# Causal mask added on VectorE inside the row minimum of negated scores, with re-divided score chunks and a split routing chain

## What was changed

The scores are computed negated: the query's norm weight and bias are multiplied by `-D**-0.5` in place of `D**-0.5`. The mask matmul is gone. On the last chunk of a row VectorE runs one `tensor_tensor_reduce` that adds a mask tile (positive, up to 512 columns wide, zeros before the last 128), writes the sum back to PSUM and takes the row minimum; the other chunks take a plain minimum. The exponential is taken with `scale=-1`. A row whose last chunk would be 128 columns wide (after 512) is divided so that it ends in 256 and 384. The routing chain becomes steps that the scheduler places singly, in rows of its own in place of the probability, gate and output buffers, and the waits on these go; logits are turned for each quarter of the rows. The weight split is in two parts, q/k/v and gate, with semaphores of their own. The tables `BEGIN` and `DUE` are other numbers (not shown).

```diff
 def chunks_of(t):
     width = (t + 1) * P
-    return [min(CHUNK, width - c) for c in range(0, width, CHUNK)]
+    widths = [min(CHUNK, width - c) for c in range(0, width, CHUNK)]
+    return widths[:-2] + [2 * P, 3 * P] if len(widths) > 1 and widths[-1] == P else widths
...
-                    pool.tensor_scalar(ln_w[:, 0, :], ln_w[:, 0, :], D ** -0.5, None, ALU.mult).then_inc(pool_consts, 1)
+                    pool.tensor_scalar(ln_w[:, 0, :], ln_w[:, 0, :], -(D ** -0.5), None, ALU.mult).then_inc(pool_consts, 1)
...
-                    diagonal = c == len(chunks_of(t)) - 1
-                    ins = three(bank("scores", g, t, h, c)[:, 0:width], [(qT_hi[:, heads], qT_lo[:, heads])],
-                                [(kT_hi[:, keys], kT_lo[:, keys])], stop=not diagonal)
-                    if diagonal:
-                        w.wait_ge(consts_cast, 4)
-                        ins = pe.matmul(bank("scores", g, t, h, c)[:, width - P:width], ident_b[:], mask_b[:],
-                                        start=False, stop=True)
-                    ins.then_inc(filled, 1)
+                    three(bank("scores", g, t, h, c)[:, 0:width], [(qT_hi[:, heads], qT_lo[:, heads])],
+                          [(kT_hi[:, keys], kT_lo[:, keys])]).then_inc(filled, 1)
...
-                    if n == 1:
-                        dve.tensor_reduce(nm, scores, AX.X, ALU.max, negate=True).then_inc(neg_max_done, 1)
+                    to = nm if n == 1 else neg_chunk_max[:, u, h % 2, c:c + 1]
+                    if c == n - 1:
+                        w.wait_ge(consts_in, 48)
+                        w.wait_ge(pool_consts, 4)
+                        ins = dve.tensor_tensor_reduce(scores, scores, mask[:, CHUNK - width:CHUNK], 1.0, -MASKED,
+                                                       ALU.add, ALU.min, to)
                     else:
+                        ins = dve.tensor_reduce(to, scores, AX.X, ALU.min)
+                    ins.then_inc(neg_max_done if n == 1 else chunk_min_done, 1)
...
-                                   bank("scores", g, t, h, c)[:, 0:width], ACT.Exp, bias=neg_max[:, u, h % 2:h % 2 + 1],
+                                   bank("scores", g, t, h, c)[:, 0:width], ACT.Exp, bias=neg_max[:, u, h % 2:h % 2 + 1], scale=-1.0,
...
-                    act.activation(w_hi[:, c, :], raw, ACT.Copy).then_inc(w_hi_done, 1)
+                    act.activation(w_hi[:, c, 0:GATE_AT], raw[:, 0:GATE_AT], ACT.Copy).then_inc(wq_hi_done, 1)
...
+                    act.activation(w_hi[:, c, GATE_AT:WCOLS], raw[:, GATE_AT:WCOLS], ACT.Copy).then_inc(wg_hi_done, 1)
...
-                    if (g, t, h, c) == (0, 8, 2, 0):
-
-                        w.wait_ge(routing, routing_total)
```

More of the change, by code:

```diff
@@ L57 @@
 WCOLS = 2 * QW + 2 * D
+GATE_AT = QW + 2 * D
 EG = E // KV
@@ L63 @@
 NSLOT = S * 2 // SLOT + E - 1
+ROUTE_DIFF, ROUTE_SEL, ROUTE_POS, ROUTE_PLACE, ROUTE_EXPERT, ROUTE_STEPS = 12, 16, 22, 27, 30, 34
+SCRATCH_TILE = 12
 SCATTER_AT, SCATTER_EVERY = 20, 3
@@ L73 @@
             "scores": "exp", "H": "hid_lo", "Y": "y_take", "XS": "xs_lo", "XT": "xT_lo", "L": "logit_copy",
-            "LT": "route_a", "RANK": "route_c"}
+            "LT": "route", "RANK": "pos"}
+SCORE_US = {128: 0.289, 256: 0.36, 384: 0.53, 512: 0.693}
 BYTES_US, LANDING = 330.0, 2.0
@@ L79, with chunk_start, chunk_at @@
 HANDOVER = {"pe": (0.0, 0.2), "act": (0.28, 0.15), "dve": (0.2, 0.13), "pool": (0.3, 0.16), "sp": (0.2, 0.2)}
-BEGIN = [31.0, 35.87, 39.38, 44.76, 50.46, 60.0, 57.39, 64.88, 73.6, 79.05, 83.36, 92.74, 102.49, 111.92,
[10 rows of a table removed]
[L93 to L97, removed]
+BEGIN = [26.59, 41.38, 29.62, 36.09, 25.65, 50.81, 47.59, 46.92, 64.18, 72.49, 75.23, 89.37, 102.35, 116.24,
[10 rows of a table added]
+DUE = {"qkv": -43.81, "rope": -12.53, "turn": -314.72, "v_lo": -91.35, "gate": 7.24, "inv": -214.95,
+       "turn_gate": 4.73, "og": 4.02, "out": 10.53, "out_add": 1.16, "scores": -12.47, "max": -5.95,
+       "exp": 18.26, "prob_step": 1.95, "pv": 7.99, "p_hi": -283.79, "p_lo": -1.72, "moe": 348.73,
+       "moe_step": 36.0, "moe_evict": -19.57, "route": 89.48, "x1": 11.16, "x2": 38.95, "x3": 39.51,
+       "logits": -17.39, "gate_w": -102.68, "scatter": 143.34, "next_w": -59.05, "wo": 575.69, "comb": 73.3,
+       "window": 0.02}
 def chunks_of(t):
     width = (t + 1) * P
-    return [min(CHUNK, width - c) for c in range(0, width, CHUNK)]
+    widths = [min(CHUNK, width - c) for c in range(0, width, CHUNK)]
+    return widths[:-2] + [2 * P, 3 * P] if len(widths) > 1 and widths[-1] == P else widths
+def chunk_start(t, c):
+    return sum(chunks_of(t)[:c])
+def chunk_at(t, tile):
+    return min(c for c, w in enumerate(chunks_of(t)) if tile * P < chunk_start(t, c) + w)
 def due_times():
@@ L173, in program_steps @@
[L173 to L176, removed]
+            add("pe XT", ("XT", i), 0.44 if q else 1.06, [("norm", q), ("ident_load",)], quarter[q] + 2)
+            add("act XT", ("xT_hi", i), 0.48, [("XT", i)], quarter[q] + 2)
+            add("dve XT", ("xT_lo", i), 0.6, [("xT_hi", i)], quarter[q] + 2)
@@ new lines, in program_steps @@
+        add("pe L", ("L", q), 1.4, [("xT_lo", 2 * q + 1), ("wr_lo",)], quarter[q] + DUE["logits"])
+        add("act L", ("logit_copy", q), 0.48, [("L", q), ("LT", q - 1) if q else None], quarter[q] + DUE["logits"])
+        add("pe L", ("LT", q), 0.25, [("logit_copy", q)], quarter[q] + DUE["logits"] + 1)
+        add("dve logit", ("route", q), 0.2, [("LT", q)], quarter[q] + DUE["logits"] + 1)
+    for k in range(4, ROUTE_STEPS):
+        step = ("pos",) if k == ROUTE_POS else ("route", k)
+        add("dve route", step, 0.43, [("route", 3) if k == 4 else None, ("const_load",) if k == 4 else None,
+                                      ("RANK",) if k == ROUTE_SEL + 1 else None,
+                                      ("pair_exp",) if k == ROUTE_EXPERT + 1 else None], DUE["route"] + k)
+        if k == ROUTE_DIFF:
+            add("act route", ("pair_exp",), 0.25, [step], DUE["route"] + k)
+        if k == ROUTE_SEL:
+            add("pe rank", ("RANK",), 1.9, [step, ("pool_consts",)], DUE["route"] + k)
@@ L188, in program_steps @@
             if g:
[L189 removed]
+                add("sp w", ("w_load", g, c), 0.45, [("wq_lo", g, c - 1), ("wg_lo", g, c - 1)] if c else [("wo_lo", g - 1)], at - 8, 640)
             add("dve w", ("centre", g, c), 2.0, [("w_load", g, c)], at if g else 0.5)
[L191 to L193 removed]
+            add("act w", ("wq_hi", g, c), 0.74, [("centre", g, c)] + [(kind, g - 1, T - 1) for kind in ("Q", "KV") if g],
+                at if g else 0)
+            add("dve w", ("wq_lo", g, c), 0.87, [("wq_hi", g, c)], at if g else 0.5)
+            later = at + DUE["gate_w"] if g else 3.0
+            add("act wg", ("wg_hi", g, c), 0.52, [("w_load", g, c), ("G", g - 1, T - 1) if g else None], later)
+            add("dve wg", ("wg_lo", g, c), 0.6, [("wg_hi", g, c)], later)
         if g:
[L195 removed]
+            add("sp w", ("wo_load", g), 0.45, [("wq_lo", g, CT - 1), ("wg_lo", g, CT - 1)], begin[g, 0, 0], 512)
         else:
[L197 removed]
+            add("sp", ("wo_load", 0), 0.5, [("wq_lo", 0, 0), ("wg_lo", 0, 0)], 0, 512)
         at = begin[g, 0, 0] + DUE["wo"]
@@ L256, in program_steps @@
                     free = old(t1, "turn_probs", p, (t1[1] + 2) // 2 - 1) if t1 else None
-                    late = [("route_c",)] if (g, t, p) == (0, 8, 1) else [("LT",)] if (g, t, p) == (0, 4, 1) else []
                     add("act S", ("exp", g, t, h, c), 0.24 + w / 1200,
-                        [("max", g, t, h, len(chunks_of(t)) - 1), free, old(t2, "inv")] + late, b + DUE["exp"])
+                        [("max", g, t, h, len(chunks_of(t)) - 1), free, old(t2, "inv")], b + DUE["exp"])
             for p in range(HG // 2):
@@ L266, in program_steps @@
                     old_p = [prob_steps[n - k] if n >= k else None for k in (2, 3)]
-                    exps = [("exp", g, t, 2 * p + hh, min(2 * i + 1, t) // 4) for hh in range(2)]
+                    exps = [("exp", g, t, 2 * p + hh, chunk_at(t, min(2 * i + 1, t))) for hh in range(2)]
                     add("pe PT", ("turn_probs", g, t, p, i), 0.218 * two,
@@ L412, in wait_ge, with build @@
             self.engine.wait_ge(sem, count)
-def build(nc, x, w_in, w_o, q_w, q_b, k_w, k_b, w_router, w_fc, w_proj, cos_sin, ident, mask, route_const, out):
+def build(nc, x, w_in, w_o, q_w, q_b, k_w, k_b, w_router, w_fc, w_proj, cos_sin, ident, mask_in, route_const, out):
     order, bank_of, prior, _ = plan_program()
@@ L439, in build @@
         kT_hi = sb("kT_hi", [P, S], F32R)
+        with nc.sbuf_tensor("logit_rows", [P, S], F32) as logit_rows:
+            pass
         kT_lo = sb("kT_lo", [P, S], F32R)
+        with nc.sbuf_tensor("routing_rows", [P, T, D], F32) as routing_rows:
+            pass
         v_hi = sb("v_hi", [P, T, D], F32R)
+        with nc.sbuf_tensor("routing_rest", [P, T * D], F32) as routing_rest:
+            pass
```

(143 more changed lines are left out.)

144 lines of the change are left out of this document (43 added, 101 removed), and 20 rows, old and new, of the table BEGIN.

## The computation

```python
xn = layernorm(x)
q, gate, k, v = split(xn @ w_qkv.T)              # 16 heads q and gate, 4 heads k and v, D = 128
q, k = rope(layernorm(q, ...)), rope(layernorm(k, ...))
scores = einsum("bhqd,bhkd->bhqk", q, k) / sqrt(D)
scores = where(causal, scores, -inf)
out = softmax(scores) @ v
att = (out * sigmoid(gate)) @ w_o.T
# mixture of 8 experts on the same xn: the two best of xn @ w_router, softmax of the pair as shares
ffn = sum over the 2 chosen experts: share * (relu(xn @ w_fc[e]) ** 2 @ w_proj[e])
x = x + att + ffn
```

## The kernel as it stood

| what | value |
|---|---|
| median of 3 runs (range) | 1586.48 us (1585.17 to 1588.71) |
| the profiled execution's own time | 1587.55 us |
| its span | 1585.7 us |
| granted TensorE clock, mean of the span | 0.995 |
| PE busy | 1537.5 us (97%) |
| DVE busy | 1317.3 us (83%) |
| ACT busy | 1162.2 us (73%) |
| PE busy in 0-20, 20-40, 40-60, 60-80, 80-120 us | 4.71, 17.31, 13.97, 17.14, 38.37 us |
| granted clock in those five stretches | 1.00, 1.00, 0.74, 0.91, 1.00 |
| PE / DVE busy in 200-300 us | 100.00 / 80.55 us |
| PE / DVE busy in 1170-1500 us | 325.92 / 286.88 us |
| chain that ended last, by engine | PE 83%, DVE 10%, ACT 3% |
| mean of one `kT_lo,qT_hi` matmul of 512, 384, 256, 128 columns | 393, 338, 284, 278 ns |
| mask matmuls (L1291) | 256 |

### Profiler output for the unedited kernel

One profiled execution on the slowest core, in us unless ns is written; L12 is line 12 of the kernel. 1 busy time (PEld: TensorE's weight loads), 2 busy tenths in 40 slices (PEclk: granted clock), 3 DMA queues, 4 the chain that ended last, 5 costly groups with the idle time before them and its releaser, 6 DMA issues.

```text
span 1585.7 us, 30241 instructions
## 1 busy us (share of the span) xinstructions
PE 1537.5 (97%) x10845; PEld 1384.2 (87%) x10845; DVE 1317.3 (83%) x2872; ACT 1162.2 (73%) x3007; POOL 520.6 (33%) x725
## 2 busy tenths in 40 slices
PE   5799999999999999999999999999999999999998
PEld 3688998998889898899898989999998899889888
DVE  7888887787898887788789888778768989888885
ACT  3577777777787777776778877777777877777775
POOL 4544443321453321122035332113104644343200
PEclk9899999999999999999999999999999999999999
DMA  3310000010211001111021001110111000101100
GB/s 116 125 39 21 22 24 19 21 47 20 81 33 31 9 23 29 50 46 28 19 74 33 18 25 29 31 49 28 36 41 61 26 18 11 31 24 45 31 7 8
DMA packets 46646, 56.67 MB, mean 36 GB/s; under 512 B 4576, under 2 KB 43232, under 8 KB 46304
## 3 DMA queue, kind: packets, MB, share of 16 engines
q1 hardware_dynamic: 43424, 46.34, 9.6%
q0 software_dynamic: 3072, 8.39, 1.7%
HBM read 42.40 MB, written 18.35 MB: 38 GB/s over the span
## 4 chain that ended last, share of the span: by engine, by line
PE 83%; DVE 10%; ACT 3%; issue 1%; DMA 1%; SPq 0%; POOL 0%; DVEq 0%; ACTq 0%; POOLq 0%
PE bank L1224 44%; PE o_bank L1224 22%; PE pt_bank L1304 13%; DVE pT_lo L1155 2%; PE bank L1276 2%; PE bank L1325 1%; DVE t_same L1115 1%; DVE neg_chunk_max L1143 1%; PE bank L1291 1%; DVE t_same L1111 1%; ACT probs L884 1%; DMA probs<-in_route_const 1%; PE bank L1340 0%; DVE sumsq L1083 0%; ACT pT_hi L903 0%
## 5 line engine op out<-in xcount | busy, mean ns | idle before, releaser
L884 ACT ACTIVATE probs<-bank,neg_max 128x512 f32<-128x512 f32 (+3 forms) x640 | 400.0, 633 | 91.8 <-DVE neg_max L1148 78.0
L1155 DVE TENSOR_TENSOR pT_lo<-pt_bank,pT_hi 128x512 fp32r<-128x512 f32 (+1 forms) x576 | 371.3, 654 | 101.2 <-ACT pT_hi L903 97.7
L903 ACT ACTIVATE pT_hi<-pt_bank 128x512 fp32r<-128x512 f32 (+1 forms) x576 | 328.5, 580 | 136.6 <-PE pt_bank L1304 88.6
L1143 DVE TENSOR_REDUCE neg_chunk_max<-bank 128x1 f32<-128x512 f32 (+3 forms) x576 | 344.4, 616 | 75.0 <-PE bank L1224 59.6
L1224 PE MATMUL o_bank<-pT_hi,v_hi 128*128 128x256 f32 x1088 | 338.5, 311 | 2.3 <-ACT oT L915 1.4
L1304 PE MATMUL pt_bank<-ident_f,probs 128*128 128x128 f32 x2176 | 319.2, 274 | 10.7 <-ACT probs L884 7.6
L756 POOL TENSOR_TENSOR t_swap<-qk_raw,table_swap 128x256 f32<-128x256 f32 (+1 forms) x256 | 132.5, 548 | 573.0 <-ACT t_same L845 572.3
L1224 PE MATMUL o_bank<-pT_hi,v_lo 128*128 128x256 f32 x1088 | 307.0, 282 | 0.0
L1224 PE MATMUL o_bank<-pT_lo,v_hi 128*128 128x256 f32 x1088 | 306.5, 282 | 0.0
L1304 PEld LDWEIGHTS pt_bank<-ident_f,probs 128*128 128x128 f32 x2176 | 249.9, 141 | 33.2 <-ACT probs L884 10.1
L1224 PE MATMUL bank<-kT_hi,qT_hi 128*128 128x512 f32 (+3 forms) x640 | 249.1, 389 | 1.8 <-ACT gate L857 1.2
(11 more groups left out here) (168 smaller groups left out, 2925.7 us busy)
## 6 DMA issues: line engine op xcount, KB each, us to landing
rows<-xs SPq DMA_DIRECT2D x23, 256.0 KB, 2.7
expert_raw<-in_w_fc SPq DMA_DIRECT2D x23, 256.0 KB, 3.0
expert_raw<-in_w_proj SPq DMA_DIRECT2D x23, 256.0 KB, 2.7
yb<-rows SPq DMA_DIRECT2D x23, 256.0 KB, 2.1
xs<-in_x SPq DMA_DIRECT2D x11, 512.0 KB, 4.7
w_raw<-in_w_in SPq DMA_DIRECT2D x7, 640.0 KB, 4.1
angles<-in_cos_sin SPq DMA_DIRECT2D x64, 64.0 KB, 1.8
acc<-in_x SPq DMA_DIRECT2D x4, 512.0 KB, 8.4
```

What stands on the lines that cost most here:

```text
L884: act.activation(probs[:, u, h % 2, c * CHUNK:c * CHUNK + width], bank("scores", g, t, h, c)[:, 0:width], ACT.Exp, bias=neg_max[:, u, h % ...
L903: act.activation(pT_hi[:, n % PT_RING, 0:width], pt_bank[n % 2][:, 0:width], ACT.Copy)\
L1143: dve.tensor_reduce(neg_chunk_max[:, u, h % 2, c:c + 1], scores, AX.X, ALU.max, negate=True)\
L1155: dve.tensor_tensor(pT_lo[:, n % PT_RING, 0:width], pt_bank[n % 2][:, 0:width], pT_hi[:, n % PT_RING, 0:width].bitcast(F32), ALU.subtract) ...
```

## A guess before measuring

TensorE was taken to bound the kernel nearly everywhere; mask 25, widths 7 and start 5 less 10 us of returning waits gave 27 us, so 1586 becomes 1560 us, range 1542 to 1580.

## On the chip

The edit saved 1.7% of the run time.

| | before | after |
|---|---|---|
| median of 4 runs (range) | 1587.56 us (1585.17 to 1588.71) | 1559.71 us (1559.23 to 1560.47) |
| ratio, 95% interval | | 0.9831 (0.9815 to 0.9846) |
| the profiled execution's own time / span | 1587.55 / 1585.7 us | 1559.9 / 1558.1 us |
| PE busy | 1537.5 us | 1508.6 us |
| DVE busy | 1317.3 us | 1323.2 us |

The account below looks back on a forecast made before the run.

Parts of the forecast that it names:

- what returns as waits: On VectorE, busier with the fused instruction: waits that return there take back 10 us of the gain.
- what the rest of the change gives: In the first 120 us: earlier q weights and a routing chain no longer blocking attention may give back 5 us.
- TensorE is the bound nearly everywhere: Whole kernel: TensorE is busy 97% of the span, so a step taken off is worth its full time there.
- The mask takes 0.06 to 0.13 us: On TensorE: 0.13 us with the score matmul behind, 0.06 before a transpose; 256 at mean 0.10 give 25 us.
- The fused instruction takes 0.1 us more: On VectorE: write-back and accumulator read add an estimated 0.1 us to a plain reduction, 26 us in all.
- the 90% forecast for VectorE: From 1170 to 1500 us, where VectorE has 287 of 330 us, its busy share rises to about 90%.
- The danger of two passes: Fused instruction takes 0.4 us more each, 100 us on VectorE, which paces late tiles; near 1600 us; slower: chance 0.10.
- The widths give 7 us: 3 tiles of each group, 48 rows: 256 + 384 for 512 + 128 saves 49 ns for each of 3 matmuls.
- The start gives 5 us: First 120 us, TensorE idle about 28 us: earlier q weights and unblocking routing may give back 5 us.
- The clock: TensorE's clock falls to 0.74 from 40 to 60 us; noted with no size of its own.

## Looking back

### Why the prediction was right

The forecast, 1560 us with the kernel faster, was right, and so was its main reason: the mask is dearer on TensorE than on VectorE. That the number fell within 1 us is luck in part: two of its terms, what returns as waits and what the rest of the change gives, were off by about 4 us each and cancelled.

The main cause, and the largest of three parts, is that the mask left TensorE. The changed kernel with the mask alone put back on TensorE, in the same order of all other work, took 1570.6 us against 1559.71: 10.9 us of some 26. The widths of the chunks gave 6.5 us (1577.09 us with the mask on TensorE and the old widths both put back in the same order, 1570.6 with the mask alone back). The rest, the split routing and weights, the lifted waits and the order, gave 8.6 us (1585.71 to 1577.09); how they share it was not tried.

- **TensorE is the bound nearly everywhere, so a step taken off it counts while VectorE keeps pace.** It held: its busy share stayed at 97%, and VectorE's share of the chain that ended last grew from 10% to 23%.
- **The mask takes 0.06 to 0.13 us with the slow matmul behind it, 25 us for 256 of them.** Right. Over the whole trace the mask steps by 39 ns in front of a float32r matmul and by 67 in front of a transpose, and a float32r matmul behind it steps by 200 instead of 120 ns (256 columns) or 313 instead of 231 (512). The work on TensorE changed by 25.4 us with the mask put back, and by 25.2 us with the mask alone moved in the kernel before. The Trainium skill, "TensorE: Matmul & The Clock Gate", section "Back-to-back issue gap", gives a single matmul of 128 columns 134 cycles at 2.4 GHz, and about 81 ns in a stream of weight loads and matmuls; as estimates from these figures of the Trainium skill, 256 masks would be about 14 or 21 us. The measurement decides: 25.4 us. In front of a float32r matmul, 80 of a mask's 119 ns stand in the step of that matmul.
- **10 us of the gain return as waits.** This is the term that was too small: 14.5 us returned (25.4 less 10.9). The forecast put it all on VectorE's fused instruction. That instruction cost 6.7 us (1552.98 us with no mask anywhere); 7.8 us more returned although no other engine had more to do (1570.6 less 1552.98 is 17.6, of 25.4). They are spread over short waits before transposes, scores, products with v and other work, 1.7 to 2.1 us each, and 2.4 us at the start, where the granted clock differed too. That TensorE, being faster, catches up with what the other engines prepare is argued, not shown; VectorE's share of the chain that ended last speaks for it, 11% with the mask on TensorE and 15% with no mask.
- **The fused instruction takes 0.1 us more than the plain reduction, 26 us in all.** Less: 9 ns in the pass (693 against 684 ns at 512 columns), and the 139 ns for reading the accumulator begin before the pass ends. To the start of the minimum over the chunks it is 64 ns more (646 against 582 at 384 columns), and VectorE's busy time is 11.1 us more than with no mask anywhere (1323.2 against 1312.1). So the 90% forecast for VectorE from 1170 to 1500 us came (296.94 of 330), but not by this instruction: with no mask it is 295.0 of 330, by the denser work. The danger of two passes, 0.4 us each and 1600 us in all, did not come.
- **The widths give 7 us.** Right: 6.5 us with the mask on TensorE, 7.2 us with it on VectorE (1566.92 against 1559.71), in an unchanged order. The forecast took mean durations, which overlap; their difference is that of the steps (231 + 113 against 120 + 175, 49 ns), so they gave the right sum.
- **The start gives 5 us, an estimate.** Somewhat small: the time that TensorE loses before 120 us fell by 6.7 us (32.8 to 26.1), and by 6.6 with the mask and the old widths put back. The end of the first attention tile came 8.5 us earlier (64.33 for 72.84 us), and 5.7 us earlier with both put back (67.14). The clock, which the forecast named without a price, was 0.74 and 0.91 in two stretches of 20 us before and 0.92 and 1.00 after, but its part is not shown: with the same start it was 1.00 throughout with the mask alone put back, and 0.90 and 0.84 in two stretches with both put back, where as much was gained. By the end of the run the whole remainder, start and order, was worth 8.6 us.
- **What the forecast left out is the order.** With the old widths and the order worked out anew from the same tables the kernel took 1601.08 us, with the order and the choice of banks held 1566.92: 34 us for the same instructions, more than the whole change. The new tables gave a good order with the new widths and a bad one with the old. The sum was right partly because the order that came with the change was a good one, which no row of the trace before could tell; that too is luck.

### What to carry to other kernels

Where one engine is busy throughout, price an instruction by the steps from start to start, its own and its neighbours' on both sides, not by its duration alone: the mask cost more in the step behind it (80 ns) than in its own (39 ns), while the slow step behind a transpose was paid back in the step before it. Then take off what returns as waits: here 14.5 of 25.4 us, half of that with no work added anywhere. In a kernel whose order is computed, hold the order when you undo a part; otherwise the run measures the order.

### What was not expected of the hardware

- A float32r matmul steps longer behind a bf16 matmul, and equally behind a float32 transpose: 256 columns step by 200 ns behind the mask and by 202 ns behind a transpose, against 120 ns behind another float32r matmul; at 512 columns 313 and 314 against 231. Behind transposes this costs nothing in sum: the last transpose steps by 28 ns instead of 109, so it and the matmul of 256 columns take 230 ns against 229. The mask and the 80 ns behind it take 119. Whether the type or something else in the change of instruction sets it was not tried.
- The fused add and minimum, which writes 512 columns back to PSUM and keeps a minimum, takes 693 ns, 9 ns more than a reduction that writes one column; its 139 ns read of the accumulator begins some 80 ns before the pass ends.
- A float32r matmul of 128 columns steps by 113 ns in the middle of a group, one of 256 columns by 120: a narrow remainder costs nearly a matmul of twice its width. The first of a group steps by 60 ns behind 512 columns, but the next group's first matmul of 256 columns then steps by 171 instead of 120, which makes up for it.
